# The carry of a chunked scan, copied by a DMA in place of VectorE

## The edit

The copy of the four last columns of each scanned tile into the carry's slot, an instruction of VectorE, becomes a DMA within the on-chip memory, on SyncE's queue: 128 partitions by 4 single floats, which lie 512 floats apart in the source. What waits for the carry waits for this DMA.

```diff
-                m_cw = vcopy(cs, AP(pf, h_i * 1024 + TC - 1,
-                                    [[PF_N * 1024, 128], [TC, DH_SUB]]),
-                             waits=[m_scan])
+                m_cw = dma(cs, AP(pf, h_i * 1024 + TC - 1,
+                                  [[PF_N * 1024, 128], [TC, DH_SUB]]),
+                           waits=[m_scan], slow=True)
                 m_carry[ti] = m_cw
```

## The computation

```python
def step(h, inp):
    dt_t, b_t, c_t, u_t = inp
    a_bar = jnp.exp(dt_t[..., None] * A[None, :, None, :])
    h = a_bar * h + (dt_t * u_t)[..., None] * b_t[:, :, None, :]
    y_t = jnp.einsum('bhds,bhs->bhd', h, c_t)
    return (h, y_t)
h0 = jnp.zeros((b, h_heads, dh, ds), x.dtype)
_, ys = lax.scan(step, h0, xs)
```

## The kernel as it stood

| | |
|---|---|
| time, median of 2 runs | 17,525.76 us (17,514.82 to 17,536.71) |
| profiled execution, its own time | 17,543.58 us |
| span of its slowest core | 17,542.2 us |
| granted TensorE clock, all cores | 1.000 |
| VectorE busy over the span | 9,299.3 us (53%) |
| GpSimd busy over the span | 6,465.1 us (37%) |
| the two scan stages (2,160 to 8,000 us, 9,640 to 15,290 us) | 11,490 us, 128 chunks, 768 tiles |
| in them: VectorE, GpSimd, TensorE, ScalarE busy | 8,438, 6,462, 2,850, 2,321 us |
| in them: mean share of the DMA engines | 0.04 and 0.03 |
| all scans (VectorE) | 768, mean 5,194 ns |
| all carry copies (VectorE) | 768, 562.7 us, mean 733 ns |

### Profiler output for the unedited kernel

The page is one execution under the profiler, slowest core; times in us unless marked ns, Lnnn a source line. Parts: engine busy times, 40 slices in busy tenths (PEclk is TensorE's granted clock), DMA queues, the critical chain, the costliest instruction groups (busy, mean ns, idle before and its releaser), DMA issues.

```text
span 17542.2 us, 72689 instructions; the slowest of 8 cores (17409.0 to 17542.2 us)
## 1 busy us (share of the span) xinstructions
PE 5422.2 (31%) x10917; PEld 1117.5 (6%) x11019; DVE 9299.3 (53%) x6813; ACT 3185.8 (18%) x3440; POOL 6465.1 (37%) x2692
## 2 busy tenths in 40 slices
PE   1124222222222221466552422222222222237555
PEld 0001000000000000011110100000000000001111
DVE  0023388888888887200002238888888888720000
ACT  0022312222212221100002332122222122100000
POOL 0000066666666665000000016666767666500000
DMA  2210100000000000200111010000000000020111
GB/s 56 64 43 31 48 4 4 3 4 4 4 4 3 4 4 9 67 25 28 39 39 41 32 47 4 4 4 3 4 4 4 4 4 3 12 73 17 30 41 41
DMA packets 354707, 376.40 MB, mean 21 GB/s; under 512 B 140024, under 2 KB 283608, under 8 KB 353248
## 3 DMA queue, kind: packets, MB, share of 16 engines
q1 hardware_dynamic: 354272, 371.75, 7.2%
HBM read 222.62 MB, written 148.91 MB: 21 GB/s over the span
## 4 chain that ended last, share of the span: by engine, by line
DVE 28%; DMA 18%; issue 17%; POOL 17%; PE 15%; ACT 2%; SPq 2%; DVEq 1%; POOLq 0%; ACTq 0%
POOL pb L234 17%; DVE pf L269 17%; PE ps_mm L280 13%; DVE pb L230 5%; DVE s_tmp L230 3%; DMA pb<-g_mid 2%; SPq L217 2%; ACT pf L275 2%; PE ps_t L286 1%; DMA g_bt<-s_bc 1%; DMA pf<-g_xn 1%; DMA g_xsc<-colA 1%; DMA g_ct<-s_bc 1%; DMA pf<-x 1%; DVE pf L230 1%
## 5 line engine op out<-in xcount | busy, mean ns | idle before, releaser
L234 POOL TENSOR_TENSOR pb<-pb 128x2048 bf16<-128x2048 bf16 x768 | 3525.6, 4591 | 7586.8 <-ACT pb L275 5654.9
L269 DVE TENSOR_TENSOR_SCAN pf<-pf,pb 128x2048 f32<-128x2048 f32 x768 | 3989.1, 5194 | 608.4 <-POOL pb L234 462.8
L234 POOL TENSOR_TENSOR pb<-pf,pb 128x512 bf16<-128x512 f32 x1920 | 2939.3, 1531 | 1237.2 <-DVE pf L269 929.0
L280 PE MATMUL ps_mm<-pb 128*128 128x512 bf16 x4514 | 2563.2, 589 | 1637.8 <-DVE pb L225 398.4
L230 DVE TENSOR_TENSOR pb<-pf,pb 128x512 bf16<-128x512 f32 x1152 | 2663.2, 2338 | 3.2 <-issue 2.9
L280 PE MATMUL ps_y<-pb,s_yd 128*16 128x512 bf16 x1536 | 799.3, 590 | 5096.3 <-DVE pb L230 4376.8
L275 ACT ACTIVATE pf<-ps_mm,s_acol 128x2048 f32<-128x2048 f32 x768 | 1441.2, 1975 | 2768.4 <-PE ps_mm L280 2768.4
L230 DVE TENSOR_TENSOR pf<-pf 128x512 f32<-128x512 f32 (+1 forms) x288 | 216.5, 752 | 1995.6 <-ACT pf L275 1191.5
L280 PE MATMUL ps_r<-pb,s_yd 128*16 128x512 bf16 x1536 | 830.9, 593 | 978.0 <-POOL pb L234 977.8
L280 PE MATMUL ps_mm<-s_rd,s_pd 64*128 64x512 bf16 (+1 forms) x1024 | 597.8, 584 | 1721.0 <-ACT pf L275 1479.8
L225 DVE CAST pb<-pf 128x512 bf16<-128x512 f32 (+3 forms) x427 | 206.3, 494 | 1741.2 <-DMA pf<-g_xsc 614.6
(11 more groups left out here) (71 smaller groups left out, 2664.0 us busy)
## 6 DMA issues: line engine op xcount, KB each, us to landing
pf<-x SPq DMA_DIRECT2D x64, 512.0 KB
g_xn<-pf SPq DMA_DIRECT2D x64, 256.0 KB
g_dt<-pb SPq DMA_DIRECT2D x256, 64.0 KB
s_rd<-g_dt SPq DMA_DIRECT2D x256, 64.0 KB
pf<-g_xn SPq DMA_DIRECT2D x64, 256.0 KB
g_x<-pf SPq DMA_DIRECT2D x64, 256.0 KB
g_mid<-pb SPq DMA_DIRECT2D x128, 128.0 KB
pb<-g_mid SPq DMA_DIRECT2D x128, 128.0 KB
```

Source lines behind the costliest of these rows:

```text
L234: o.tensor_tensor(out=d, in0=x, in1=y, op=op), waits)
L269: return S.op("v", lambda o, d=dst, a0=d0, a1=d1: o.tensor_tensor_scan(out=d, data0=a0, data1=a1, initial=0.0, op0=ALU.mult, op1=ALU.add), ...
L280: sp=stop, sk=skip: o.matmul(out=ot, lhsT=lh, rhs=rh, start=st, stop=sp, skip_group_check=sk), waits)
```

## Forecast, written ahead of the run

The prediction took VectorE and GpSimd to pace each other in the scan stage. Removing 768 copies at 0.2 us saves 154 us, with the DMA hidden: 17,526 less 154 gives 17,372 us; predicted 17,370 us, range 17,080 to 17,570.

## Measured

About level: a run takes 0.36% less time than it did.

| | before | after |
|---|---|---|
| time, median (runs) | 17,536.94 us (32) | 17,457.09 us (33) |
| lowest to highest | 17,429.38 to 17,546.26 us | 17,440.27 to 17,573.52 us |
| ratio after/before, 95% interval | | 0.9964 (0.9955 to 0.9973) |
| VectorE's carry copies, sum | 562.7 us | none |
| first and second product with C on VectorE, all 1,152, sum | 2,663.2 us | 3,025.6 us |

What follows compares the result with a forecast made beforehand.

Steps and rivals of the forecast that it cites:

- the direction: Whole kernel: faster, 17,526 to 17,370 us; chances faster by over 2% 0.17, within 2% 0.78, slower 0.05.
- 0.2 us a tile, 154 us in all, leave the path: Scan stage, VectorE: removing 768 copies saves about 0.17 us of work and perhaps 0.03 us of start each.
- the copy's 0.73 us mean was mostly waiting: VectorE's carry copy: its 733 ns mean is mostly waiting for GpSimd, which moves to the next product; median 170 ns.
- land in about 3 us: SyncE's queue: the carry DMA of 512 single floats lands in about 3 us, hidden before its readers need it.
- 15 and 90: Scan stage: a tile takes about 15 us, from 11,490 us over 768, and a chunk 90 us.
- move back by about 9 us: SyncE's queue: the next chunk's four loads wait behind the first tile's carry, about 9 us later, still far ahead of use.
- The way to end slower: Scan stage: earlier scans overlap GpSimd's products and stretch; one more in each of 128 chunks is 442 us, about 17,970 us.

## Afterwards

### Why the direction came out right and the reason wrong

**The main cause.** The kernel became faster because the two cores of a pair no longer drift apart, not because VectorE has less to do: the changed part itself, the two scan stages, became 10.5 us slower. So the direction was forecast for a reason that did not hold, and that it came out right is luck. A pair (cores 0 and 1, 2 and 3, and so on) is called parted when its two spans differ by more than 40 us; the late core was the even one wherever the cores' spans are known. In the profiled run of the kernel before, cores 2 and 6 arrived 43 and 41 us behind their partners at the second sequence's projection stage and lost time there: core 2 needed 1,185.9 us for the stage beside 1,088.9 us after the change. As the time is that of the slowest core, one such pair sets it. Runs with a parted pair were 79 of 83 of the kernel before (the first 32 judged by their time, the rest by the cores' spans) and 3 of 33 of the changed one; of the changed one with one more 4 KB load at the start, 0 of 6. Among runs in which no pair parted, the changed kernel is the slower one: 17,440 to 17,483 us in 30 runs against 17,421 to 17,439 us in 4 runs before, the only 4 there were.

**What the late core loses its time to.** Of core 2's 97.0 us in the stage, 26.5 us are in its eight weight loads (issued over 45.26 us instead of 18.67) and 68.0 us in stores of the scan's inputs (`g_du`, `g_bt`, `g_ct`), of which twelve hold SyncE's queue for 5.8 to 9.5 us each instead of 1.7 to 3.6. All these long ones lie opposite its partner's stores of single scales (`g_xsc`, 128 single floats, about 10 us each), when both cores' times are counted from their own starts. One such place, on the late core and then on its partner (start us, us, issues):

```profile
core 2 of [0, 1, 2, 3, 4, 5, 6, 7], span 17542.2 us
9530.22 0.59 SPq L217 DMA_DIRECT2D g_du<-pb  x1
9532.30 1.16 SPq L217 DMA_DIRECT2D g_dt<-pb  x2
...
9535.41 0.59 SPq L217 DMA_DIRECT2D g_du<-pb  x1
9543.77 1.16 SPq L217 DMA_DIRECT2D g_dt<-pb  x2
core 3 of [0, 1, 2, 3, 4, 5, 6, 7], span 17409.0 us
9532.98 30.01 SPq L217 DMA_DIRECT2D g_xsc<-colA  x4
```

The first `g_du` store ahead of the partner's scales lets the queue go on after 2.08 us, the one opposite them after 8.36 us. It is so in every parted pair that was profiled: of the steps of SyncE's queue in this stage (from one DMA's issue to the next) that are over 2 us longer than the same step on cores 0 and 1 of the kernel before, 139 of 140 on the nine late cores and all 93 on their partners lie opposite the other core's scale stores, which take up 17 to 19% of the stage. With one core's times shifted by 60 us either way, at most one of the 233 does. On the 46 cores of pairs that stayed together there are 2 such steps. Together, both cores store their scales at the same time; apart, one core's scale stores meet the other's loads and stores. No experiment took these stores away, so this is read from the traces alone. The early core has long steps too, but loses less: core 3 took 1,119.6 us for the stage, and 1,093.9 us after the change.

**It is visible before a carry is moved.** In eight profiled kernels with 32 pairs, 9 pairs parted, and they are the 9 whose odd core reached the first projection stage, at about 1.02 ms, 0.2 to 3.2 us ahead of the even one, each counted from its own start. In the other 23 the odd core was 2.7 to 15.5 us behind. The first carry is moved after 2.15 ms. In the changed kernel the odd cores were 9 to 15 us behind in all four pairs. On core 2 and then core 3, before (first loads of x: start us, us):

```profile
1023.30 10.82 SPq L217 DMA_DIRECT2D pf<-x  x4
...
1020.08 11.46 SPq L217 DMA_DIRECT2D pf<-x  x4
```

And after:

```profile
1023.59 11.20 SPq L217 DMA_DIRECT2D pf<-x  x4
...
1036.61 8.45 SPq L217 DMA_DIRECT2D pf<-x  x3
```

That the set-back is what keeps a pair together is argued from these 32 pairs; it was not set on purpose in any run. Moving the carry by DMA in only the first or only the second sequence left 5 and 8 parted runs of 12; keeping the copy and adding the DMA, 9 of 12; dropping both, 8 of 11. So neither the transfers alone nor the missing copies alone do it.

**The step that failed: 0.2 us a tile, 154 us in all, leave the path.** That was taken from the copy's median of 0.17 us plus its start. Measured with no carry at all, neither copied nor moved, the copy's price was 19.3 us over both scan stages, 0.025 us a tile. The copy started 0.10 us after the scan, and while it ran VectorE carried out one of the two waits that the first product needs; without the copy the product starts 0.18 us after the scan instead of 0.21 us. In the tiles where GpSimd's 4 us product runs beside it, the end is GpSimd's, and not even the 0.03 us is kept: both products were done 6.30 us after the scan in either kernel. That the copy's 0.73 us mean was mostly waiting, and would move to the next product, was right: the products rose by 362 us.

**The term that was missing: a new wait.** The prediction put nothing for the wait at the carry's readers, because the DMA would be done long before. It is done, but the scan two tiles on has one semaphore more to wait for, and VectorE carries out 764 semaphore instructions more (9,556 instead of 8,792); the idle time just ahead of a scan rose by about 0.07 us. Of 768 times that, 54 us, part is hidden: where GpSimd holds a scan up, the scan that starts later became as much shorter (7.82 instead of 7.88 us). With the copy kept and the DMA added beside it, the two stages grew by 30.1 us. Sum of the two terms: 30.1 - 19.3 = 10.8 us slower, and the scan stages show 10.5. That it is the wait, and not the traffic of the transfers, was not tested apart.

**What held.** The carry was expected to land in about 3 us and to stay hidden; SyncE goes on after 2.11 us. A tile takes 12.5 us and a chunk 75 us, not 15 and 90 as the prediction had it: the 11,490 us that it divided hold other work too, and the two scan stages take 9,606 of them. The next chunk's loads were expected to move back by about 9 us and still to come far ahead of their use. Counted from the scan's start they moved from 2.83 to 10.02 us, by 7.2 us, at no cost: the matmuls that use them begin 0.01 us ahead of the next scan before and 0.08 us after. But SyncE had finished the two loads that these matmuls read 8.6 us ahead of them before and only 1.2 us after, so "far ahead" no longer holds.

**The way to end slower** was that scans starting sooner would stretch beside GpSimd's products, to 17,970 us. Scans did lengthen, from 5,194 to 5,326 ns on average, but at no cost. All of it lies in the 32 chunks that begin at step 0 and have no carry to fold in, one in four: there the first tile's scan went from 4.42 to 8.30 us (medians, core 0) and all scans together from 980.6 to 1,104.3 us, yet such a chunk, up to the next one's first scan, takes 72.55 us instead of 72.63. In the other 96 the scans became 21.5 us shorter in all, and a chunk takes 0.12 to 0.16 us longer.

**What the profile of before had shown.** Two of eight cores stood 82 us or more above all the others, each with a partner 128 to 133 us below. The prediction used durations of the slowest core alone; the 100 us that no instruction of the scan could move, and that the standing of two cores to each other could, were in the list of spans.

**Left open.** Why the changed program sets the odd cores back in the first millisecond, where its instructions are the same, isn't known. The lost time grows steadily and sits mostly in the loads of weights from memory: from a 512 KB load of the gate or up weights to the first store behind it, the mean is 7.23 to 7.42 us on the odd cores of the changed program (with and without one more load at the start) and 7.01 to 7.19 us on its even ones; on all cores of the other six kernels it is 6.80 to 7.22 us. Nor is it known by what the scale stores of one core hold up the other's transfers. The Trainium skill, page "HBM Reference", section "Specifications (TRN2)", says that the two cores of a domain share its bandwidth. That fits losses that come in pairs, but no run here shows that bandwidth is what binds.

### What to carry to other kernels

When the time is the slowest of several cores, read every core's span before costing a change: a gap between partners that is larger than the change's own sum decides the outcome, and one profile of the slowest core hides it. Compare the changed stage by itself, first to last instruction, before giving it credit for the total. When partners part, lay their DMA queues side by side and look for what the long transfers lie opposite to. A small instruction during which the engine carries out the next one's waits, or behind which another engine ends later anyway, is nearly free, and replacing it by a DMA buys a wait at each reader.

### What the runs showed of the hardware

- Two cores that run the same program side by side either stay within 3 us of each other at the second projection stage or part by 25 to 43 us; the late one then loses about 70 to 100 us in a stage of 1,090 us, in transfers that lie opposite its partner's stores of 128 single floats. Which it is went with a few microseconds in the first millisecond.
- VectorE started a copy that waits for its own scan 0.10 us after the scan's end (761 of 768 in the kernel before), and a product that waits for the scan and for TensorE 0.17 us after it (749 of 768 in the changed one): one semaphore more, one instruction more, 0.07 us more. The wait for a DMA ahead of a scan cost the same, though that DMA was long done.
- A DMA of 128 x 4 single floats within the on-chip memory held SyncE's queue for 2.11 us, with 0.60 us of issue; 768 of them more than doubled the DMA packets of the kernel (354,707 to 760,229), and added beside the kept copy they and the waits for them cost 30.1 us of 9,606 us of scan stages.
